# Exact bf16 quantised product, residual sum on GpSimd, routing search ahead of shared steps, five scatters per six gathers

## The chip, the cores and the metric

The kernel runs on one core of a Trainium2 chip. Its engines are TensorE (PE, with its weight loads as PEld), VectorE (DVE), ScalarE (ACT), GpSimd (POOL) and SyncE (SP), each with its own instruction queue, in order; they meet only through semaphores. The metric is device time in microseconds of one execution; several executions of each kernel are compared.

## The reference

Five stages follow each other on activations of 8 batches x 288 rows x 256 features. A token mixer makes 256 rows per batch, and 32 text rows are appended. Then come a linear attention with decay (8 heads), a quantised feed-forward product, an agent attention and a mixture of 8 experts, two per row, plus a shared gated network. The parts that matter here:

```python
h = h + _L0_ffn_ref(_layernorm(h, axis=-1), L0_ffn_weight)
...
    scale = jnp.clip(jnp.max(jnp.abs(...x)), 1e-05) / pos      # per row, pos = 7
    q = jnp.clip(jnp.round(x / scale), -neg, pos) * scale       # neg = 8
...
    tern = jnp.where(n > 0.5, 1.0, jnp.where(n < -0.5, -1.0, 0.0))
    q = tern * scale                                            # scale per output feature
...
    return jnp.einsum('bsi,oi->bso', xq, wq)                    # x @ Hadamard before it
...
    scores = jax.nn.softmax((xf @ gate_w.T), axis=-1)
    top_vals, top_idx = jax.lax.top_k(scores, K)                # K = 2 of 8 experts
...
    z = jnp.einsum('te,ted->td', w_dense, eo)
    z = z + _gated_mlp(xf, Ws1, Ws2)
```

The quantised activations are integers from -8 to 7 and the ternary weights are -1, 0 and 1; both are exact in bf16.

## The kernel before

The 2304 rows lie in SBUF as 18 tiles of 128 rows in `hres`: two for each batch and two of text rows, four batches to a tile. A unit is the two tiles of a batch, or three where the text tile is complete (unit 3). The last batch is taken as three units of one tile each (`parts`).

**Attention and FFN** (`attention_and_ffn`). Each engine runs a loop over steps b = -2 to 7, in which batch n = b + 1 is projected, batch b is scored, weighed and written out, and unit u = b - 1 goes through the FFN. The order in each queue is written out by hand. On PE the end of a step is: `projections(n)`, whose last part is `ternary(u)` (line 1126), first output tile, `denominators`, first scores, `spread_out(n)` (line 1018), second output tile. `spread_out` writes banks 2 to 5 of PSUM, and banks 2 and 3 hold the FFN rows of unit u, so it waits for `h2_done` of that unit. On DVE the end of a step is: `add(u)` (line 1512), which adds the FFN rows times their scale to `hres`; `rows_sums(b + 3)`, the statistics of a later batch; `invert(n)` (line 1418), whose reciprocal `spread_out` waits for; `mask(n, 0)`; `divide(n)`. On POOL it is: two products for the denominators (line 1708), then `rows_root(b + 3)` (lines 616 and 619), the power and the shift made from those statistics. In `ternary` each product runs twice, with the high and the low half of the scaled ternary weights. `ffn_split` (lines 1469 to 1478), at b = 0 on DVE, scales the weights by `wrow` and splits them.

**Mixture** (`mixture`). First come normed rows, gate scores and the shared network, steps `shared_hidden(k)` on PE, k = 0 to 17, three per group of three tiles, each followed by a silu on ACT and `gated(k)` on DVE, and `shared_output(b)` on PE, taken into `hres` by `take(b)` on DVE. Among these DVE picks two experts (`top_two`), PE counts (`count`), DVE numbers the rows (`slots`) and makes a table of which row belongs to which block (`block_of_row`, line 2624), and six one-hot tables (`one_hot`, line 2629); POOL (`tile_part`, line 2811) and ACT (`row_part`) make factors from the block table; PE finds the source of each place by products (`find`, line 2297), and `sources` and `expert_of_block` on DVE make the indices. Then 43 blocks of 128 rows pass through their expert: POOL gathers rows (line 2816), PE transposes them (`turn_rows`, line 2311), multiplies (`hidden`, `second`, line 2340), ACT copies out, POOL scatters (line 2824). A gather may start when its buffer was turned (`e_turned`); there are NX = 4 gather buffers and NY = 4 output buffers, and the scatter of block j - 8 follows the gather of block j. Behind the last scatter SP fetches the rows back, and DVE combines them, with the last two groups of the shared network between.

## Time and profile before

| | |
|---|---|
| three executions | 627.95 us median (625.04 to 628.0) |
| profiled execution | 625.87 us, span 624.1 us, granted clock 0.937 |
| PE busy | 549.2 us, 88% of the span |
| DVE busy | 408.5 us, 65% |
| ACT busy | 279.2 us, 45% |
| POOL busy | 228.6 us, 37% |

```profile
PE   5899948799999999999999776798897999999983
DVE  2498975758788887898888866645674332222166
POOL 2367781501121211212112115751014777777300
PEclk9999967889999999999999987679998999999977
```

Each digit is the busy share of one fortieth of the span, 15.6 us, in tenths, and PEclk is TensorE's granted clock in tenths of 2.4 GHz. The token mixer ends near 92 us, attention and FFN near 382 us, the preparation of the mixture near 480 us, the block loop near 587 us. In the order of time a row is: start, duration (of a run of equal instructions, as one), engine, line, operation, output and inputs, shapes, count, and in brackets the idle time before it with what ended it. The chain of waits is followed back from the last instruction.

### The profile page before, as it was taken

How to read it: one execution, taken by the hardware profiler on the slowest of the kernel's cores; microseconds unless marked ns; L12 is line 12 of the kernel's file. 1: busy time of each engine (PE TensorE's matmuls, PEld its weight loads, DVE VectorE, ACT ScalarE, POOL GpSimd, SP SyncE). 2: the span in 40 equal slices, each digit the busy share in tenths (PEclk: the TensorE clock that was granted, in tenths of full speed). 3: DMA queues.
4: the chain of work that ended last, by engine and by line, in shares of the span. 5: the costliest groups of instructions: out<-in, count | busy, mean ns of one | idle time of the engine just before them, and what ended most of it. 6: DMA issues, size and time to landing. Idle time of an engine off the chain costs nothing. (4 is left out here: it accounts for less than half of the span.)

```text
span 624.1 us, 11683 instructions
## 1 busy us (share of the span) xinstructions
PE 549.2 (88%) x4038; PEld 475.5 (76%) x4038; DVE 408.5 (65%) x1034; ACT 279.2 (45%) x590; POOL 228.6 (37%) x342
## 2 busy tenths in 40 slices
PE   5899948799999999999999776798897999999983
PEld 4799837688898989898988553566786999988862
DVE  2498975758788887898888866645674332222166
ACT  1543334525455565565564343736311555554300
POOL 2367781501121211212112115751014777777300
PEclk9999967889999999999999987679998999999977
DMA  6312113000000000000000703202001333333267
GB/s 220 99 51 68 34 52 101 1 1 2 2 1 2 2 1 2 2 1 2 3 1 1 254 1 103 75 27 77 1 2 50 101 104 102 103 103 109 97 202 216
DMA packets 27444, 37.03 MB, mean 59 GB/s; under 512 B 4541, under 2 KB 22782, under 8 KB 27390
## 3 DMA queue, kind: packets, MB, share of 16 engines
q1 hardware_dynamic: 23166, 24.78, 12.9%
q0 software_dynamic: 4224, 11.54, 6.0%
q8 instruction: 33, 0.54, 0.4%
q14 instruction: 21, 0.17, 0.1%
HBM read 25.95 MB, written 10.35 MB: 58 GB/s over the span
## 5 line engine op out<-in xcount | busy, mean ns | idle before, releaser
L2747 DVE TENSOR_TENSOR w1raw<-ps,w1raw 128x192 f32<-128x192 f32 x43 | 15.4, 358 | 69.0 <-ACT w1raw L2527 69.0
L670 PE MATMUL ps<-b_x_hi,wa_hi 128*128 128x288 f32 x192 | 57.7, 301 | 0.5 <-PEq L104 0.5
L671 PE MATMUL ps<-b_x_lo,wa_hi 128*128 128x288 f32 x192 | 57.3, 298 | 0.0
L672 PE MATMUL ps<-b_x_hi,wa_lo 128*128 128x288 f32 x192 | 57.1, 297 | 0.0
L1641 POOL TENSOR_TENSOR c_rstd<-c_ve,mhalf 128x2 f32<-128x2 f32 (+2 forms) x20 | 13.5, 676 | 112.4 <-DVE c_ve L564 112.4
L2816 POOL DMA_INDIRECT kv<-x_rows,r_src_i x43 | 41.8, 972 | 27.1 <-issue 10.4
L1708 POOL TENSOR_TENSOR w1raw<-w1raw 128x288 f32<-128x288 f32 x16 | 16.6, 1057 | 80.5 <-DVE w1raw L1399 80.5
L2340 PE MATMUL ps<-w,w1raw 96*128 x172 | 44.6, 381 | 1.3 <-ACT w1raw L2539 1.3
L1393 DVE TENSOR_TENSOR w1raw<-ps,decay 128x960 f32<-128x960 f32 x32 | 36.8, 1151 | 7.8 <-PE ps L1036 6.0
L1036 PE MATMUL ps<-w1raw 64*128 64x160 f32 (+2 forms) x384 | 38.3, 342 | 0.9 <-DVE w1raw L1424 0.9
L670 PEld LDWEIGHTS ps<-b_x_hi,wa_hi 128*128 128x128 f32 x192 | 36.6, 191 | 1.3 <-issue 0.9
L1036 PEld LDWEIGHTS ps<-w1raw 64*128 64x128 f32 x384 | 32.1, 198 | 6.8 <-DVE w1raw L1424 1.1
L671 PEld LDWEIGHTS ps<-b_x_lo,wa_hi 128*128 128x128 f32 x192 | 36.7, 191 | 0.4
L672 PEld LDWEIGHTS ps<-b_x_hi,wa_lo 128*128 128x128 f32 x192 | 36.7, 191 | 0.0
L1399 DVE SCALAR_TENSOR_TENSOR w1raw<-b_ex,w1raw 128x576 f32<-128x576 f32 x32 | 25.1, 784 | 14.6 <-ACT w1raw L1219 14.3
L284 PE MATMUL ps<-a_nk,a_ewt 128*128 128x256 f32 (+1 forms) x128 | 32.4, 400 | 2.5 <-ACT a_eq L362 2.5
L670 PE MATMUL ps<-w_hi,f_w 128*128 x86 | 32.7, 380 | 0.8 <-DVE f_w L2657 0.8
L1261 ACT ACTIVATE c_xn<-hres,c_shift,c_rstd 128x256 f32<-128x256 f32 x18 | 9.9, 594 | 51.4 <-POOL c_shift L1650 51.4
L2340 PEld LDWEIGHTS ps<-w,w1raw 96*128 96x128 f32 x172 | 29.3, 189 | 4.4 <-issue 2.1
L670 PE MATMUL ps<-d_x,w_hi 128*128 128x384 f32 x72 | 26.8, 372 | 5.3 <-DVE x L2572 5.3
L1052 PE MATMUL ps<-w1raw,b_v 128*64 128x288 f32 (+1 forms) x256 | 30.4, 363 | 1.0 <-DVE b_yt L1379 0.4
L1215 ACT ACTIVATE b_ex<-ps 128x576 f32<-128x576 f32 x32 | 20.9, 654 | 22.3 <-PE ps L672 22.3
(390 smaller groups left out, 1626.5 us busy)
## 6 DMA issues: line engine op xcount, KB each, us to landing
d_x<-y_rows SPq DMA_DIRECT2D x18, 256.0 KB, 4.1
w1raw<-in_W_t SPq DMA_DIRECT2D x8, 384.0 KB, 6.2
x_rows<-w1raw SPq DMA_DIRECT2D x6, 384.0 KB, 2.6
a_xt<-in_x_t SPq DMA_DIRECT2D x8, 256.0 KB, 3.5
a_xfl<-in_x_flat SPq DMA_DIRECT2D x8, 256.0 KB, 2.8
out<-hres SPq DMA_DIRECT2D x16, 128.0 KB, 3.9
w<-in_W_t SPq DMA_DIRECT2D x8, 192.0 KB, 4.5
w1raw<-in_Ws_t SPq DMA_DIRECT2D x1, 768.0 KB, 9.9
```

The lines of the kernel that those rows point to most:

```text
L284: mm = nc.tensor.matmul(ps[:, 4 + part, t * D:(t + 1) * D], ewt[:, s, t * P:(t + 1) * P], nk[:, b % 2, s, part * D:(part + 1) * D], start= ...
L670: nc.tensor.matmul(out, x_hi, w_hi, start=start, stop=False)
L671: nc.tensor.matmul(out, x_hi, w_lo, start=False, stop=False)
L672: return nc.tensor.matmul(out, x_lo, w_hi, start=False, stop=stop)
L1036: mm = nc.tensor.matmul(ps[:, bank(j) + r, col:col + n], held[rows, keys], qk[rows, NP + j, T - n:T], start=True, stop=True)
L1052: mm = nc.tensor.matmul(ps[DK * r:DK * r + DK, 6 + j % 2, T - n:T], rows[:, h * DK:(h + 1) * DK], a[:, j % 2, r, col:col + n], start=s == ...
L1215: nc.scalar.activation(ex[:, i % 2], ps[:, group(i):group(i) + 2, 0:T], ACT.Exp)
L1393: nc.vector.tensor_tensor(a[:, j % 2], ps[:, bank(j):bank(j) + 2, 0:AW], g["decay"][:, 2 * j:2 * j + 2, :], ALU.mult).then_inc(masked, 1)
L1399: nc.vector.scalar_tensor_tensor(out=qk[:, qk_tiles(i), 0:T], in0=ex[:, i % 2], scalar=1.0, in1=qk[:, qk_tiles(i), 0:T], op0=ALU.min, op1= ...
L1708: nc.gpsimd.tensor_tensor(z[:, j, :], z[:, j, :], qk[:, NP + j, 0:T], ALU.mult).then_inc(qz_done, 1)
L2340: mm = nc.tensor.matmul(ps[:, 6 + u, 0:D], e_ht[:, u, k, :], w2[:, k, bass.ds(e, 1), :].rearrange("p a f -> p (a f)"), start=k == 0, stop= ...
L2816: pool.indirect_dma_start(xg[j % NX], None, x_rows, bass.IndirectOffsetOnAxis(ap=src_i[:, j:j + 1], axis=0)).then_inc(gathered[j % NX], 16)
```

## The change

The ternary weights stay unscaled, in bf16, and so do the quantised activations: one product in place of two. The scale of the output features (`wrow`) is applied by DVE with the row scale, into `qm`; POOL then adds `qm` to `hres` (`add_unit`), behind `rows_root(b + 3)` in its queue. For the last three tiles DVE adds itself (`add_part`). `scaled_rows` waits for the sums of the unit before, since both use `qm`. In the mixture `count` moves in front of `shared_hidden(7)`, `find` in front of `shared_output(2)`, and on DVE the one-hot tables follow the block table, with `take(1)` and `gated(10)` behind the indices. The block loop has 6 gather buffers and 14 output buffers, and scatters start later, five for every six gathers, with the rest at the end.

```diff
-        q_t = sb("c_q_t", [P, NT * D], F32R)
+        q_t = sb("c_q_t", [P, NT * D], BF16)
...
-        had, tw_hi, tw_lo = (g["ffw"][:, i] for i in range(3))
+        had = g["ffw"][:, 0]
+        tern_t = sb("b_tern_t", [P, FC, D], BF16)
+        wrow = sb("b_wrow", [P, D])
...
                 if b == 0:
-                    pe.wait_ge(rows_read, 2)
+                    pe.wait_ge(rows_read, 3)
...
-                pe.wait_ge(tern_ready, 1)
+                pe.wait_ge(prep, 5)
...
-                        for k, w in enumerate((tw_hi, tw_lo)):
-                            mm = nc.tensor.matmul(tile_rows(u)[:, t, :], of_unit(q_t, u)[:, fc, t * P:(t + 1) * P],
-                                                  w[:, fc, :], start=fc + k == 0, stop=fc + k == 2)
+                        mm = nc.tensor.matmul(tile_rows(u)[:, t, :], of_unit(q_t, u)[:, fc, t * P:(t + 1) * P],
+                                              tern_t[:, fc, :], start=fc == 0, stop=fc == FC - 1)
...
             def scaled_rows(u):
                 act.wait_ge(inv_done, u + 1)
+                ge(act, h2_done, whole_units(u))
...
             def ffn_split():
                 nc.vector.tensor_copy(had, hraw)
-                dve.wait_ge(rows_read, 2)
-                dve.wait_ge(ternt_ready, 1)
-                step = Steps(dve, ternt_ready, 1)
-                step(nc.vector.tensor_tensor(tern_t, tern_t, wrow.rearrange(
-                    "p (a f) -> p a f", a=1).to_broadcast([P, FC, D]), ALU.mult))
-                step(nc.vector.tensor_copy(tw_hi, tern_t))
-                nc.vector.tensor_tensor(tw_lo, tern_t, tw_hi.bitcast(F32), ALU.subtract)
+                dve.wait_ge(rows_read, 3)
...
             def add(u):
                 dve.wait_ge(ff_done, u + 1)
-                for t, i in enumerate(unit(u)):
-                    r = hres[:, i, :]
-                    last = nc.vector.scalar_tensor_tensor(out=r, in0=tile_rows(u)[:, t, :],
-                                                          scalar=xsc[:, slots(u)][:, t:t + 1], in1=r,
-                                                          op0=ALU.mult, op1=ALU.add)
-                last.then_inc(h2_done, 1)
+                for t in range(len(unit(u))):
+                    last = nc.vector.scalar_tensor_tensor(out=qm[:, slots(u)][:, t, :], in0=tile_rows(u)[:, t, :],
+                                                          scalar=xsc[:, slots(u)][:, t:t + 1], in1=wrow[:],
+                                                          op0=ALU.mult, op1=ALU.mult)
+                last.then_inc(scaled_back, 1)
+
+            def add_part(u):
+                dve.wait_ge(scaled_back, u + 1)
+                r = hres[:, unit(u)[0], :]
+                nc.vector.tensor_tensor(r, qm[:, slots(u)][:, 0, :], r, ALU.add).then_inc(h2_done, 1)
...
             for u in parts:
                 add(u)
+                add_part(u)
                 agent_norm_sums(u)
...
+            def add_unit(u):
+                pool.wait_ge(scaled_back, u + 1)
+                r = hres[:, 2 * u:2 * u + 2, :]
+                last = nc.gpsimd.tensor_tensor(r, qm[:, 0:2, :], r, ALU.add)
+                if ends(u):
+                    r = hres[:, text_tile(u), :]
+                    last = nc.gpsimd.tensor_tensor(r, qm[:, 2, :], r, ALU.add)
+                last.then_inc(h2_done, 1)
...
                 if 2 <= b + 3 < B:
                     rows_root(nc, g, pool, b + 3)
+                if is_unit(u):
+                    add_unit(u)
...
-        NX, NY, NG = 4, 4, 5
-        LAG = 8
+        NX, NY, NG = 6, 14, 5
+        GROUP = NY // 2
+        LAG = 10
...
-        y_stored = [sem(f"f_y_stored{u}") for u in range(NY)]
+        y_stored = [sem(f"f_y_stored{u}") for u in range(2)]
...
             shared_hidden(6)
+            count()
             shared_hidden(7)
-            count()
             shared_hidden(8)
             shared_output(1)
             shared_hidden(9)
             shared_hidden(10)
+            find()
             shared_output(2)
-            find()
             shared_hidden(11)
...
-                    ge(act, y_stored[u], 16 * ((j - 2) // NY))
+                    ge(act, y_stored[u // GROUP], 16 * GROUP * ((j - 2) // NY))
...
             block_of_row()
-            take(1)
-            gated(9)
-            gated(10)
             for part in range(6):
                 one_hot(part)
+            gated(9)
             sources()
             expert_of_block()
+            take(1)
+            gated(10)
             take(2)
             gated(11)
...
+            def scattered(j):
+
+                return max(0, (j - LAG + 1) * 5 // 6)
...
-            for j in range(NB + LAG):
-                if j < NB:
-                    gather(j)
-                if j >= LAG:
-                    scatter(j - LAG)
+            for j in range(NB):
+                gather(j)
+                for n in range(scattered(j - 1), scattered(j)):
+                    scatter(n)
+            for n in range(scattered(NB - 1), NB):
+                scatter(n)
```

## Rows read from the trace of the kernel before

**Rows 1.** Stretches: length, busy PE, PEld, DVE, ACT, POOL, granted clock, DMA share, GB/s.

```profile
215.00:250.00 35.00, 34.76 (x356) 30.92 (x352) 29.04 (x71) 17.98 (x33) 5.97 (x11) 1.00 0.00 1
...
473.00:476.00 3.00, 2.34 (x6) 1.92 (x7) 0.61 (x2) 0.00 (x0) 1.36 (x2) 0.66 0.37 117
```

**Rows 2.** Order of time, routing stage, all engines.

```profile
451.90 0.45 PE L670 MATMUL ps<-d_x,w_hi 128*128 128x384 f32 x1 [2.22 <-DVE x L2572]
...
457.98 2.79 POOL L2811 TENSOR_TENSOR w1raw<-w1raw,r_tile_no 128x1548 bf16<-128x1548 bf16 x1 [30.29 <-DVE w1raw L2624]
...
461.10 4.05 PE L2278 MATMUL ps<-ws,x 128*128 128x256 f32 x18
...
461.83 5.29 DVE L2629 TENSOR_TENSOR x<-w1raw,r_row 128x768 bf16<-128x768 f32 x6
...
469.72 1.15 POOL L2816 DMA_INDIRECT kv<-x_rows,r_src_i  x1 [8.96 <-DVE r_src_i L2648]
...
471.97 0.21 DVE L2638 CAST r_bex_i<-r_bex 128x43 uint32<-128x43 f32 x1
...
473.66 1.84 PE L2278 MATMUL ps<-ws,x 128*128 128x256 f32 x4 [3.00 <-DVE d_ht_last L2572]
...
479.34 0.60 PE L2311 MATMUL ps<-ident,kv 128*128 128x128 f32 x4
```

**Rows 3.** Chain of waits in order of time, block loop: start, us, what.

```profile
485.08 0.87 PE ps L2340 x4
...
541.76 0.88 PE ps L2340 x4
```

**Rows 4.** Order of time, end of the block loop.

```profile
561.28 0.99 POOL L2824 DMA_INDIRECT y_rows<-kv,r_dst_i  x1 [0.30 <-issue]
...
583.34 1.12 PE L2340 MATMUL ps<-w,w1raw 96*128 x4 [0.60 <-ACT w1raw L2539]
```

**Rows 5.** Order of time on PE, 205 to 222 us: start, us, engine, line, operation.

```profile
207.09 1.11 PE L1126 MATMUL ps<-f_w,c_q_t 128*128 128x256 f32 x8
...
211.31 1.13 PE L1018 MATMUL ps<-b_rd,b_spread 32*128 32x72 f32 x32
```

**Rows 6.** Order of time on PE, the bf16 search products.

```profile
464.99 1.85 PE L2297 MATMUL ps<-x,w1raw 128*86 128x128 bf16 x30
```

**Rows 7.** Order of time, the same step, DVE and POOL.

```profile
208.24 0.88 DVE L1512 SCALAR_TENSOR_TENSOR hres<-ps,c_xsc,hres 128x256 f32<-128x256 f32 x2 [0.65 <-PE ps L1126]
...
211.22 0.20 POOL L619 TENSOR_TENSOR b_shift<-b_nmu,b_rstd 128x2 f32<-128x2 f32 x1
```

**Rows 8.** Groups by form, POOL, 0 to 75 us: count, busy, mean ns, idle before.

```profile
L495 POOL TENSOR_TENSOR a_hn<-a_hn,a_lng 128x512 f32<-128x512 f32 x5 | 6.4, 1272 | 1.7 <-ACT a_hn L368 1.7
```

**Rows 9.** Order of time, PE and POOL, at spread_out of batches 2 and 5.

```profile
181.70 1.13 PE L1018 MATMUL ps<-b_rd,b_spread 32*128 32x72 f32 x32 [0.24 <-issue]
...
181.87 0.19 POOL L619 TENSOR_TENSOR b_shift<-b_nmu,b_rstd 128x3 f32<-128x3 f32 x1
...
275.02 1.13 PE L1018 MATMUL ps<-b_rd,b_spread 32*128 32x72 f32 x32 [0.22 <-issue]
...
275.03 0.20 POOL L619 TENSOR_TENSOR b_shift<-b_nmu,b_rstd 128x2 f32<-128x2 f32 x1
```

**Rows 10.** Order of time, DVE and PE, at spread_out of batch 1.

```profile
149.52 0.69 DVE L1476 TENSOR_TENSOR f_w<-c_xn,f_w 128x512 fp32r<-128x512 f32 x1
...
152.35 1.13 PE L1018 MATMUL ps<-b_rd,b_spread 32*128 32x72 f32 x32 [1.15 <-DVE b_rd L1418]
```

**Rows 11.** Groups by form, DVE, 60 to 385 us.

```profile
L1441 DVE TENSOR_TENSOR hres<-ps,hres 128x256 f32<-128x256 f32 x2 | 0.8, 409 | 1.0 <-PE ps L672 1.0
```

**Rows 12.** Order of time, DVE and POOL, 203 to 208 us.

```profile
203.99 0.73 DVE L1399 SCALAR_TENSOR_TENSOR w1raw<-b_ex,w1raw 128x576 f32<-128x576 f32 x1
...
204.81 2.10 POOL L1708 TENSOR_TENSOR w1raw<-w1raw 128x288 f32<-128x288 f32 x2 [8.42 <-DVE w1raw L1399]
...
205.12 1.12 DVE L1399 SCALAR_TENSOR_TENSOR w1raw<-b_ex,w1raw 128x576 f32<-128x576 f32 x1 [0.39 <-ACT w1raw L1219]
```

More of the change, by code:

```diff
@@ L792, in attention_and_ffn @@
         pool_prep = sem("b_pool_prep")
-        tern_ready = sem("b_tern_ready")
+        scaled_back = sem("b_scaled_back")
         tern_turned = sem("b_tern_turned")
         rows_read = sem("b_rows_read")
-        ternt_ready = sem("b_ternt_ready")
         kv_in = sem("c_kv_in")
@@ L1095, in turn_unit @@
                 if u == 0:
-                    pe.wait_ge(rows_read, 2)
+                    pe.wait_ge(rows_read, 3)
                 for fc in range(FC):
@@ L1330, in _ @@
                     act.wait_ge(tern_turned, 1)
-                    nc.scalar.copy(tern_t, ps[:, 2, :].bitcast(BF16)[:, 0:FC * D].rearrange(
-                        "p (c f) -> p c f", c=FC)).then_inc(ternt_ready, 1)
+                    nc.scalar.copy(tern_t[:], ps[:, 2, :].bitcast(BF16)[:, 0:FC * D].rearrange(
+                        "p (c f) -> p c f", c=FC)).then_inc(rows_read, 1)
                     act.wait_ge(tern_turned, 2)
-                    nc.scalar.copy(wrow, ps[:, 3, 0:D]).then_inc(rows_read, 1)
+                    nc.scalar.copy(wrow[:], ps[:, 3, 0:D]).then_inc(rows_read, 1)
                     nc.scalar.copy(ub[:], ps[:, 3, D:2 * D]).then_inc(rows_read, 1)
@@ L1461, in ffn_weights @@
                                                           in1=tneg[:, c, :], op0=ALU.is_gt, op1=ALU.subtract)
-                last.then_inc(tern_ready, 1)
+                last.then_inc(prep, 1)
                 for c in range(FC):
@@ L2121, in mixture @@
         xg = [tiles[:, u, :] for u in range(NX)]
-        yo = [tiles[:, NX, :], tiles[:, NX + 1, :], g["e"][1]["junk"][:, 1, :], g["ub"][:]]
+        yo = [old[:, 2 * NC * TP + u * D:2 * NC * TP + (u + 1) * D] for u in range(9)]
+        yo += [g["e"][1]["junk"][:, u, :] for u in range(4)] + [g["ub"][:]]
         split = g["ffw"][:].rearrange("p a c d -> p (a c) d")
@@ L2206, in fetch @@
                 sp.dma_start(yg[:, i % NG], rows[:, i]).then_inc(fetched[i % NG], 16)
-            for u in range(NY):
-                sp.wait_ge(y_stored[u], 16 * ((NB - u + NY - 1) // NY))
+            for u in range(2):
+                sp.wait_ge(y_stored[u], 16 * sum(j // GROUP % 2 == u for j in range(NB)))
             for i in range(NG):
@@ L2824, in scatter @@
                 pool.indirect_dma_start(y_rows, bass.IndirectOffsetOnAxis(ap=dst_i[:, j:j + 1], axis=0),
-                                        yo[j % NY], None).then_inc(y_stored[j % NY], 16)
+                                        yo[j % NY], None).then_inc(y_stored[j // GROUP % 2], 16)
+            def scattered(j):
+                return max(0, (j - LAG + 1) * 5 // 6)
             def lo_w1(n):
```

2 lines of the change are left out of this document (removed).

## The prediction

> **What bounds the kernel now.** I read the busy times by stage first, then the chain of waits, then the order of time around each edited line. In the attention stage TensorE (PE) is busy 34.76 of 35 us [rows 1], so there a product taken away is time taken away, and a wait put into PE's queue is time added. In the routing stage (about 440 to 480 us) PE and VectorE (DVE) take turns waiting: PE idles 2.22 us for gated step 7 and 3.00 us for gated step 11 [rows 2]. In the block loop PE steps at (541.76 - 485.08) / 24 = 2.36 us a block [rows 3], while GpSimd (POOL) needs 0.99 + 0.30 us for a scatter [rows 4] and about as much for a gather, 2.57 a block; from about 542 us that chain runs over POOL. The reader should see three limits: PE, the PE-DVE hand-overs, and late in the loop POOL.
>
> **Bf16 product.** Eight products of 256 columns take 1.11 us [rows 5], with a last one of about 0.28, so they are 0.12 apart. Four remain. The nearest bf16 row is 30 products of 128 columns in 1.85 us, 0.06 apart [rows 6], so I take 0.11 at 256 columns. A unit of two tiles saves 8 x 0.12 - 4 x 0.11 = 0.5 us of PE, the unit of three 0.7. If the bf16 form is no denser (0.12 apart) it saves 0.48; if its spacing were doubled, nothing. The ScalarE copy before it keeps its size: nothing.
>
> **The sum moved to POOL.** DVE still makes one pass per tile of the same shape (0.88 us for two [rows 7]): it writes qm instead of hres. New is POOL's add of 512 columns; the nearest rows are the same form and width at 1.27 us [rows 8], and half of that, 0.64, more for the third tile of unit 3. But h2_done now comes from POOL, and spread_out of batch n waits for h2_done of unit n - 2, the one of this very step. In POOL's queue add_unit stands behind rows_root of batch n + 2, which itself waits for statistics that DVE makes after add. (Unit u is the two or three 128-row tiles of batch u, batch n the one whose spread_out is meant.) In the step shown, POOL ends shift at 211.42 [rows 7] and PE starts spread_out at 211.31 without idling [rows 5]. With the product 0.5 earlier (DVE waited 0.65 for it, so it moves by the whole 0.48) POOL ends shift at 210.94, the add at 212.2, and PE goes on at about 212.3: 1.0 later than before, instead of 0.5 earlier. Batch 4 has the same pattern, 1.0. Batch 2, whose root has three tiles: 182.06 - 0.48 + 1.27 + 0.1 = 182.97 against 181.70 [rows 9], +1.3. Batch 5, whose unit has three tiles: 275.23 - 0.34 + 1.27 + 0.64 + 0.1 = 276.9 against 275.02 [rows 9], +1.9 (DVE has less waiting to give there, so I take half of the 0.7, 0.34, for its shift). Behind spread_out in PE's queue stand the second output tile and the next batch's scores, and DVE's divide waits for it, so nothing hides this. Batches 6 and 7 have no rows_root in front; the add fits, and the gain there is 0 to 0.48 each, I take 0.25 in all since DVE runs behind PE in one of them. Together +4.95. The price per add could be as little as a half (if a second pass shares its start-up) or 1.5 times as much if VectorE disturbs it: -2.6 to +2.5 in all.
>
> **Wait on h2_done in scaled_rows, rows_read 3, prep 5.** The unit before is added 20 us earlier; the other two are the same events under other names. Nothing; they would cost something only if POOL fell a whole step behind.
>
> **Weights split dropped.** At batch 1 two casts and a multiplication (0.69 us [rows 10]) leave DVE in front of the reciprocal for which spread_out idled 1.15 us [rows 10]. They are worth more than that together, so PE is the next bound: -1.15 (0 to -1.15).
>
> **The last units.** Unit 6 ends on PE: -0.4. For the three single tiles DVE carries a further pass each in a serial chain of add, statistics and rows: the nearest is a sum of the same width at 0.41 [rows 11], both operands in SBUF here, so 0.35 to 0.45: +1.1. Attention and FFN: 4.95 - 1.15 - 0.4 + 1.1 = +4.5.
>
> **Routing search moved forward.** count() comes in front of shared step 7, so gated step 7 no longer waits for the nine numbering steps behind it; I give the whole 2.22 us idle [rows 2] less a rounding, 2.15. The block table then ends at 455.8 instead of 457.98, and the six one-hots (5.29 us [rows 2], 461.83 before) begin at once: 461.1. But POOL's tile_part (2.79 us [rows 2]) now lies beside them instead of beside work in PSUM. Where both engines read two SBUF operands, a DVE pass of 0.73 takes 1.12 beside a POOL sum, just as long as the first of the two POOL sums runs on [rows 12]. So the cost is between 0 (no exclusion) and 2.79; I take nearly all, 2.7, as that row shows waiting and not a shared rate. The Trainium skill says the same of this place (SBUF — State Buffer, section SBUF: two separate sides): a DVE pass with two SBUF inputs and a GpSimd pass that reads SBUF lock each other out for a whole instruction. By that rule, which these rows bear out, moving the table beside the one-hots gives back most of what it wins.
>
> One-hots then end at 463.8; source and gated step 9 follow, and the first gather starts at about 467 instead of 469.72. That alone shortens nothing, since PE reaches the block loop at 479.34, late. What decides is PE: shared_output(2) now waits for take(1), which stands behind sources and expert_of_block: expert_of_block ended 2.46 us after the first gather began [rows 2], and two tiles of take(1) are 0.75 more, so 470.1. Then 18 products 3.8 (4.05 with the tail of the last), shared step 11 2.1 (12 products of 384 columns, an estimate from the 0.12 of 256 columns), its gated step 0.9, 18 products 3.8: 480.7 against 479.34 [rows 2], +1.4. And PE has almost nothing from 459 to 470. After 3.00 us idle the granted clock of 473 to 476 us was 0.66, so at the lower of its two levels (1.2 GHz) for part of it [rows 1]; that last output took 5.7 us instead of 3.8 [rows 2]. This slow stretch stays, only earlier, and the sum above has none yet: +1.6 to +1.9. I take 1.6. Front: +3.0; bounds -1.3 (+1.4 less the 2.7 of the exclusion, and no slow stretch) and +4.
>
> **Block loop.** Six gather buffers and six gathers per five scatters need 11 x 1.285 / 6 = 2.356 us a block, just under PE's 2.36, and 16 scatters are left over; POOL issues the last at about 583 if nothing holds it, so it waits for PE's last block. PE then steps at 2.36 to the end: its second-to-last output comes at 485.08 + 41 x 2.36 = 581.9 or earlier, against 583.34 [rows 4]. The last steps have no hidden product and are shorter: 1.4 to 2.2, I take 1.9. The tail behind the last scatter holds the same work and moves as a whole. The 14 output buffers are there to let scatters lag; no wait on them ends last.
>
> **Sum.** +4.5 + 3.0 - 1.9 = +5.6. The profiled execution has 625.87 us (span 624.1), so 631.5. The four known times (627.95, 625.04, 628.0, 625.87) have a mean of 626.7, 0.8 above the profiled one, and the median of the three is 627.95; I forecast 632.3.
>
> **Rivals.**
> 1. *The front costs nothing*: DVE and POOL overlap freely and the clock stays up. For it: a 2.22 us idle at 449.7 was followed by a normal product [rows 2]. Then the front is -1.3: 625.87 + 4.5 - 1.3 - 1.9 = 627.2, with the 0.8 628.0. Chance 0.22.
> 2. *The clock falls in attention*: each new idle of 1.5 to 2.8 us ends in a slow stretch of 1.9 us. Against it PE is full on both sides. Three of the four: +5.7, 638. Chance 0.13. The Trainium skill (TensorE: Matmul & The Clock Gate, What's actually happening) says that the slow state is the default and activity releases it; the second of rows 1 shows such a fall after 3.00 us idle.
> 3. *The add is covered, and the kernel is faster*: POOL's sum ends before PE gets to spread_out. The price is then a gain of 0.5 at batches 2 to 4 and 0.7 at 5: attention -2.9. It decides if the sum takes under about 0.1 us beyond rows_root, or goes ahead of it. With the front at +3.0 that is 625.87 - 2.9 + 3.0 - 1.9 + 0.8 = 624.9, with the front at -1.3 620.6. Against: 1.27 [rows 8] and the order of the queue. Chance 0.10.
> 4. *The change doesn't do what it says*: bf16 products are as dear as the eight: 0.5 to 0.7 back at each of five units, +2.9, 635.2. Chance 0.05.
>
> **Numbers.** The forecast has 0.50. Same means within 0.5%, about what a measurement of this kernel can tell from no change, 3.1 us. Faster: half of rival 3 and a little of 1, 0.07. Same: the rest of 3, 0.20 of 1, and 0.07 of the forecast's low end, 0.32. Slower: 0.61. The range 626.5 to 637.5 leaves out rival 3 and half of 2.
>
> **What would show it.** spread_out of batches 2 to 5 with 1.5 to 2.8 us idle, released by POOL's sum; that of batch 1 without its 1.15; one-hots of the first three together about 2.7 us longer than 2.65; the first gather near 467 and the first row transpose of the loop near 482, both plus the shift before them; no POOL-paced chain after the 24th block. I am wrong if spread_out is released by DVE, or if the loop starts earlier relative to the one-hots than I say.

## The result

The changed kernel takes 632.4 us (median of four runs, 631.8 to 632.6) against 627.0 us of the kernel before (four runs, 625.0 to 628.0) beside it: a ratio of 1.0088 with a 95% interval of 1.0058 to 1.0118. The forecast was 632.3 us. Later, in the last set of runs, the same pair gave 1.0107 (1.0063 to 1.0151). The change is slower by 0.9 to 1.1%, which is the amount that was forecast. That the total fits so well is partly luck: several of the terms behind it were off by 1 to 3.4 us and offset each other, and this part is mostly about them.

Span and busy times of the page of the changed kernel:

```profile
span 630.0 us, 11617 instructions
PE 547.3 (87%) x4002; PEld 470.9 (75%) x4002; DVE 410.2 (65%) x1034; ACT 278.7 (44%) x590; POOL 237.7 (38%) x350
```

PE has lost only 1.9 us of busy time to the cheaper product, DVE has gained 1.7 and POOL 9.1 us. None of this says why the span grew by 5.9 us; the order of time does.

**Attention.** The changed kernel at spread_out of batch 2 (columns: start, us, engine, line, operation, out<-in, count, idle time before it and its releaser):

```profile
178.61 0.88 DVE L1504 SCALAR_TENSOR_TENSOR c_qm<-ps,c_xsc,b_wrow 128x256 f32<-128x256 f32 x2 [0.16 <-PE ps L1124]
...
181.18 0.88 POOL L616 TENSOR_TENSOR b_rstd<-b_ve,mhalf 128x3 f32<-128x3 f32 x1 [3.41 <-DVE b_ve L564]
...
182.28 1.27 POOL L1661 TENSOR_TENSOR hres<-c_qm,hres 128x512 f32<-128x512 f32 x1
...
183.70 1.13 PE L1017 MATMUL ps<-b_rd,b_spread 32*128 32x72 f32 x32 [1.65 <-POOL hres L1661]
```

DVE's scaled copy is done at 179.5 us. POOL sits idle for 3.41 us, but the instruction at the head of its queue is rows_root, which waits for statistics that DVE makes behind that copy; so the sum starts at 182.28 and PE, which needs nothing of the sum but its event, waits 1.65 us for it. Before, the same spread_out began without such a wait [rows 9]. Batches 3 and 4, and batch 5 with its third tile:

```profile
214.28 1.13 PE L1017 MATMUL ps<-b_rd,b_spread 32*128 32x72 f32 x32 [1.11 <-POOL hres L1661]
245.70 1.13 PE L1017 MATMUL ps<-b_rd,b_spread 32*128 32x72 f32 x32 [1.10 <-POOL hres L1661]
...
278.68 1.27 POOL L1661 TENSOR_TENSOR hres<-c_qm,hres 128x512 f32<-128x512 f32 x1
...
279.90 0.73 POOL L1664 TENSOR_TENSOR hres<-c_qm,hres 128x256 f32<-128x256 f32 x1
280.77 1.42 PE L1017 MATMUL ps<-b_rd,b_spread 32*128 32x72 f32 x32 [2.62 <-POOL hres L1664]
```

The last of these takes 1.42 us and not 1.13. Stretches of the same trace around it (length, busy PE, PEld, DVE, ACT, POOL, granted clock, DMA share, GB/s):

```profile
278.00:281.00 3.00, 0.38 (x14) 0.30 (x12) 1.43 (x2) 2.08 (x4) 2.55 (x4) 1.00 0.00 0
281.00:284.00 3.00, 3.00 (x41) 2.87 (x38) 1.42 (x2) 0.00 (x0) 0.00 (x0) 0.58 0.02 5
```

Behind the longest of the waits TensorE was granted 0.58 of its full clock for 3 us, mostly its lower level (1.2 GHz). Behind the three shorter ones spread_out takes its usual 1.13 us.

The product itself is as forecast, four matmuls in 0.61 us, one spacing of 0.11 us:

```profile
209.09 0.61 PE L1124 MATMUL ps<-b_tern_t,c_q_t 128*128 128x256 bf16 x4
```

**Routing.** The changed kernel, all engines (everything is about 8.4 us later than before when this stage begins: gated step 5 at 447.0 us instead of 438.6):

```profile
464.20 7.88 DVE L2640 TENSOR_TENSOR x<-w1raw,r_row 128x768 bf16<-128x768 f32 x6
464.36 3.43 POOL L2822 TENSOR_TENSOR w1raw<-w1raw,r_tile_no 128x1548 bf16<-128x1548 bf16 x1 [28.32 <-DVE w1raw L2635]
...
474.68 1.15 POOL L2827 DMA_INDIRECT kv<-x_rows,r_src_i  x1 [6.88 <-DVE r_src_i L2659]
...
477.02 1.08 DVE L2590 TENSOR_TENSOR hres<-ps,hres 128x256 f32<-128x256 f32 x3
...
477.92 6.55 PE L2289 MATMUL ps<-ws,x 128*128 128x256 f32 x18 [4.45 <-DVE hres L2590]
...
491.25 0.60 PE L2322 MATMUL ps<-ident,kv 128*128 128x128 f32 x4
```

The six one-hots take 7.88 us instead of 5.29 and tile_part 3.43 instead of 2.79 [rows 2]. The first gather is issued 3.4 us earlier than before relative to gated step 5, and nothing comes of it: PE waits 4.45 us for take(1) (L2590), which DVE now reaches last, and turn_rows(0), the first work of the block loop, comes 3.6 us later.

**Block loop.** PE's outputs of single blocks late in the loop, in the kernel before:

```profile
568.49 1.03 PE L2340 MATMUL ps<-w,w1raw 96*128 x4
...
571.26 0.44 PE L2311 MATMUL ps<-ident,kv 128*128 128x128 f32 x2 [0.47 <-DMA kv<-x_rows,r_src_i]
571.53 1.05 PE L2340 MATMUL ps<-w,w1raw 96*128 x4
```

The same in the changed kernel:

```profile
584.16 1.03 PE L2351 MATMUL ps<-w,w1raw 96*128 x4
586.53 1.03 PE L2351 MATMUL ps<-w,w1raw 96*128 x4
```

In the kernel before POOL went from one issue to the next without a wait from 544 to 580 us [rows 4], and PE then waited for gathers that POOL issued late; its outputs came 3.04 and 2.85 us apart there (571.53 - 568.49, 574.38 - 571.53). In the changed kernel they stay 2.36 us apart to 586.53 and come closer after it. (At its last scatter POOL waits for its output rows in either kernel, 1.05 us before and 0.97 here, so the very end of its queue shows no difference.)

### The profile page after: what moved, and what is told of

The parts are those of the page before. It is cut to its first block and busy times, and to the rows that moved or that the text cites. A ratio compares the mean times of both kernels' runs of the same rounds, so it can differ in the third digit from the quotient of the medians.

```text
span 630.0 us, 11617 instructions
## 1 busy us (share of the span) xinstructions
PE 547.3 (87%) x4002; PEld 470.9 (75%) x4002; DVE 410.2 (65%) x1034; ACT 278.7 (44%) x590; POOL 237.7 (38%) x350
## 5 line engine op out<-in xcount | busy, mean ns | idle before, releaser
L2289 PE MATMUL ps<-ws,x 128*128 128x256 f32 x90 | 24.3, 417 | 8.1 <-DVE hres L2590 4.5
L2835 POOL DMA_INDIRECT y_rows<-x,r_dst_i x28 | 27.6, 984 | 9.2 <-issue 6.7
```

What stands on the lines that cost most here:

```text
L2289: mm = nc.tensor.matmul(ps[:, 6 + t // 2, (t % 2) * D:(t % 2) * D + D], s_ht(b, i)[:, t * P:t * P + P], ws2[:, i, :], start=i == 0, stop=i ...
L2835: pool.indirect_dma_start(y_rows, bass.IndirectOffsetOnAxis(ap=dst_i[:, j:j + 1], axis=0), yo[j % NY], None).then_inc(y_stored[j // GROUP ...
```

## Where the time went, stage by stage

Two traces of each kernel are needed for this, since TensorE's clock doesn't fall in the same places in every execution. Each kernel of the experiments below has one trace, and the two kernels of the case have two (the second ones are experiments of their own). Every number here is the difference of two starts in one trace, in us. The marks are: the start of spread_out of batch 1 and of batch 7, ScalarE's first cast of the mixture stage, gated step 5, turn_rows(0), gated step 12 (the first behind the block loop), and the end of the span.

```
kernel                  to b1   b1-b7  b7-mix  mix-g5  g5-turn  turn-g12  g12-end   span
before                  152.3   180.8   49.6    55.9    40.7     109.3     35.5    624.1
before, again           151.5   180.8   52.4    52.3    40.8     109.4     35.4    622.6
changed                 153.1   187.0   53.1    53.8    44.3     106.6     32.1    630.0
changed, again          152.8   187.0   53.1    53.9    44.4     106.6     31.6    629.3
ffn_only                152.8   187.0   53.0    54.2    40.8     109.2     35.4    632.4
front_only              152.2   180.8   50.2    51.9    44.0     109.3     35.4    623.8
loop_only               153.5   180.8   51.9    52.5    40.8     106.7     31.7    617.9
bank_free_early         151.4   179.2   56.4    52.6    43.7     106.7     31.6    621.6
sum_before_root         151.4   179.4   53.2    54.2    44.3     106.6     31.9    621.1
product_twice           151.0   180.9   52.1    53.7    44.3     106.7     33.5    622.2
take_first              152.9   187.0   53.0    53.7    40.5     106.8     33.1    627.0
tile_after_hots         153.1   186.9   53.1    54.2    47.5     106.8     31.8    633.5
old_routing_bank_free   152.3   179.1   53.2    54.0    40.7     106.7     35.1    621.1
last_sums_on_pool       152.0   179.1   55.7    56.1    40.5     106.7     31.7    621.7
```

Read down a column. Batches 1 to 7 come out at 180.8 in every kernel without the new product, at 187.0 in every kernel with it as changed, at 179.1 to 179.4 with its wait mended: within 0.3 us in fourteen traces. (The one with the product made twice is at 180.9.) The routing (g5-turn) and the loop (turn-g12) repeat as well, between kernels with the same code there, within 0.7 and 0.3. The other columns do not: b7-mix differs by up to 3.4 and mix-g5 by up to 4.2 us between kernels whose code there is the same. In those stages PE has gaps of 1 to 3 us, and its clock goes up and down. Two of these columns follow the clock closely:

- mix-g5: the mean granted clock of the stretch is 0.76 in the two traces that take 55.9 and 56.1 us, and 0.80 to 0.87 in the other twelve, which take 51.9 to 54.2 us. The first trace of the kernel before is one of the two slow ones, so the 2.1 us by which the changed kernel is shorter here are not its doing.
- g12-end: `shared_output(4)`, 18 products, takes 4.15 us in the seven traces with 31.6 to 32.1 us, 4.91 and 5.66 in those with 33.5 and 33.1, and 6.70 to 7.16 in the five with 35.1 to 35.5. So most of the difference of 3.5 us is whether TensorE has its full clock there.

## The experiments

**Which part costs what.** The change falls into three parts that can be made alone; each of the next three kernels is the kernel before with one of them.

```diff
-                        for k, w in enumerate((tw_hi, tw_lo)):
-                            mm = nc.tensor.matmul(tile_rows(u)[:, t, :], of_unit(q_t, u)[:, fc, t * P:(t + 1) * P],
-                                                  w[:, fc, :], start=fc + k == 0, stop=fc + k == 2)
+                        mm = nc.tensor.matmul(tile_rows(u)[:, t, :], of_unit(q_t, u)[:, fc, t * P:(t + 1) * P],
+                                              tern_t[:, fc, :], start=fc == 0, stop=fc == FC - 1)
...
+                if is_unit(u):
+                    add_unit(u)
```

> The kernel before with the quantised feed-forward product in one bf16 matmul and the residual sum on POOL, and nothing of the routing or of the block loop changed. Theory (the sum behind POOL's root sets the end): the starts of spread_out of batches 2 to 5 show growing shifts of about +2, +3, +4 and +5.8 us against before, gated(5) comes about 8.4 us later and the whole is +8 (about 635 us against 627), since the tail behind the block loop gains nothing here. Rival (attention is worth the +5.6 us seen at the end of the full change, the rest being a shift of the clock's phase that any kernel gives back): about 632.5 us with the tail's shared_output(4) near 4.2 us. If the wait were hidden by other work: 627.

Measured: 632.9 us against 624.1, ratio 1.0139 (1.0077 to 1.0202), +8.7 us by the ratio. The waits are those of the changed kernel (1.66 us at batch 2, and 2.62 us at batch 5 with a slow spread_out behind it):

```profile
280.55 1.50 PE L1017 MATMUL ps<-b_rd,b_spread 32*128 32x72 f32 x32 [2.62 <-POOL hres L1664]
```

The first theory stands. By the medians this part alone costs more than the whole change; its interval holds 1.0088 too.

```diff
             shared_hidden(6)
+            count()
             shared_hidden(7)
-            count()
...
+            find()
             shared_output(2)
-            find()
```

> The kernel before with only the order of the routing stage changed: count in front of shared_hidden(7), find in front of shared_output(2), the six one-hots directly behind block_of_row. Theory: the six one-hots take 7.9 us instead of 5.3, since POOL's tile_part lies beside them, and TensorE waits about 4.4 us for them; turn_rows(0) comes about 3 us later, so about 630 us. Rival (the move costs nothing because the first gather comes 3 us earlier): 627. Rival (a gain as the stage is rid of two rounds of waits): 625.

Measured: 628.4 against 624.1, 1.0064 (1.0031 to 1.0097), +4.0 us; g5-turn is 44.0, +3.3 us. One-hots (7.88 us) and the wait are those of the changed kernel:

```profile
466.13 6.17 PE L2278 MATMUL ps<-ws,x 128*128 128x256 f32 x18 [4.52 <-DVE hres L2579]
```

```diff
-        NX, NY, NG = 4, 4, 5
+        NX, NY, NG = 6, 14, 5
...
-            for j in range(NB + LAG):
...
+            for j in range(NB):
+                gather(j)
+                for n in range(scattered(j - 1), scattered(j)):
+                    scatter(n)
```

> The kernel before with only the block loop's buffers and the five scatters per six gathers. Theory: the loop is no longer paced by POOL's last scatters, its last silu comes 2 us earlier, and the last scatter lands earlier, so that the fetches behind the loop are issued back to back, TensorE keeps its full clock (1.00) in the tail and shared_output(4) takes about 4.2 us and not 6.7: in all -5 us, about 622. Rival (the tail's clock depends on where the stages before it fell in time and not on this change): -2 us, about 625, with shared_output(4) still near 6.7 us.

Measured: 620.2 against 624.1, 0.9947 (0.9917 to 0.9978), -3.3 us by the ratio. In its trace the loop is 2.6 us and the part behind it 3.8 us shorter than in the kernel before: -6.4 together, more than the ratio bears out (-5.2 to -1.4 us). So this pair of traces shows more than the kernel gains in general; which of the two parts varies, the ratio can't tell. The three parts add up to +9.4 us by their ratios and the whole change to +5.5 or +6.7, which their intervals allow.

**What PE waits for in attention.** PE needs the banks of the product, which are free as soon as DVE has copied them. The sum on POOL reads SBUF. So the wait can be put on the copy, without anything being taken away that order needs:

```diff
-                ge(pe, h2_done, b - 1)
+                ge(pe, scaled_back, b - 1)
...
-                pe.wait_ge(h2_done, b)
+                pe.wait_ge(scaled_back, b)
```

> The changed kernel with one thing different: in spread_out and output_text TensorE waits for the product rows to be read out of their banks (VectorE's scaled copy) and not for the sum of POOL behind it. Theory: the idle times in front of spread_out of batches 2 to 5 (1.65, 1.11, 1.10 and 2.62 us) go away, the clock does not fall at batch 5, and the end comes 4.95 + 1.3 = about 6 us earlier than in the changed kernel: about 626 us. Rival (TensorE then waits for VectorE's next step or for the row sums instead): 630 to 632, with an idle time of about 1 us in the same places put down to DVE.

```profile
180.25 1.13 PE L1017 MATMUL ps<-b_rd,b_spread 32*128 32x72 f32 x32
...
180.55 1.28 POOL L1661 TENSOR_TENSOR hres<-c_qm,hres 128x512 f32<-128x512 f32 x1
...
272.76 1.13 PE L1017 MATMUL ps<-b_rd,b_spread 32*128 32x72 f32 x32 [0.36 <-issue]
```

PE has begun before POOL's sum has, and at batch 5 spread_out has its full clock again. Batches 1 to 7 take 179.2 us, 7.8 less than in the changed kernel and 1.6 less than before. The ratio to before is 1.0011 (0.9978 to 1.0044); the changed kernel had 1.0088 and 1.0107. So 7.8 us go from this stretch and 5 to 6 from the end. In its trace some are lost again at once, b7-mix is 56.4 and not 53.1 us. Stretches in it, bank_free_early and then the changed kernel:

```profile
360.00:375.00 15.00, 12.03 (x54) 8.37 (x52) 6.65 (x30) 3.92 (x9) 1.18 (x4) 0.50 0.00 0
```

```profile
360.00:375.00 15.00, 11.56 (x84) 8.86 (x82) 11.02 (x56) 4.58 (x12) 4.42 (x9) 0.89 0.31 115
```

PE is about as busy in both, at half its full clock in the first. (The windows lie at different places of the code, since the changed kernel is 9.6 us later here, so the counts of matmuls can't be compared.)

The other way to the same end is the order of POOL's queue:

```diff
+                if is_unit(u):
+                    add_unit(u)
                 if 2 <= b + 3 < B:
                     rows_root(nc, g, pool, b + 3)
-                if is_unit(u):
-                    add_unit(u)
```

> The changed kernel with the order of two steps of POOL's queue turned round: the residual sum of unit b-1 in front of rows_root of batch b+3, TensorE still waiting for the sum. Theory (most of the wait is the sum's own 1.27 us behind VectorE's scaled copy, and some is the wait behind rows_root): the starts of spread_out still slip, but by less than the +1.22, +0.97, +0.98 and +1.80 us of the changed kernel, and no idle time is put down to rows_root; the end is 2 to 5 us earlier than in the changed kernel, a ratio to before of about 1.003. Rival (the place in the queue is the whole cause): no idle time at all in front of spread_out, and the same time as with the banks freed early, ratio 1.001. Rival (the place in the queue does nothing): 1.009.

```profile
176.93 0.88 DVE L1504 SCALAR_TENSOR_TENSOR c_qm<-ps,c_xsc,b_wrow 128x256 f32<-128x256 f32 x2 [0.16 <-PE ps L1124]
177.88 1.29 POOL L1661 TENSOR_TENSOR hres<-c_qm,hres 128x512 f32<-128x512 f32 x1 [1.80 <-DVE c_qm L1504]
...
179.49 0.88 POOL L616 TENSOR_TENSOR b_rstd<-b_ve,mhalf 128x3 f32<-128x3 f32 x1 [0.32 <-DVE b_ve L564]
180.30 1.13 PE L1017 MATMUL ps<-b_rd,b_spread 32*128 32x72 f32 x32
```

The same sum, as long as before, ends at 179.2, in time that POOL spent idle, and still before rows_root could start. 623.3 against 624.6, ratio 0.998 (0.996 to 1.0001), batches 1 to 7 in 179.4 us. My theory here (part of the wait is the sum's own length) falls, the first rival stands: the place in the queue is the whole cause of the waits for POOL. At batch 5 PE still idles 0.58 us, and what ends that is DVE's reciprocal.

**What the cheaper product is worth.** As sum_before_root, with the product's matmuls made twice into the same bank.

```diff
+                    for fc in range(FC):
+                        mm = nc.tensor.matmul(tile_rows(u)[:, t, :], of_unit(q_t, u)[:, fc, t * P:(t + 1) * P],
+                                              tern_t[:, fc, :], start=fc == 0, stop=fc == FC - 1)
```

> As sum_before_root (the sum of the residual in front of rows_root in POOL's queue), with every bf16 product issued twice into the same bank, so that TensorE's product of a tile has four matmuls again, as in the kernel before; the output is the same. Theory (the bf16 product is what brings the starts of spread_out 0.3 us a batch ahead of before, and it is lost again behind batch 7 as TensorE, with less to do, is granted its lower clock earlier): the starts of spread_out of batches 2 to 7 fall back by 0.2 to 0.4 us a batch, some 2 us at batch 7, the stretch from batch 7's spread_out to the last tiles is about 2 us shorter than in sum_before_root, and the end is the same within 1 us, ratio 0.998. Rival (the product is on TensorE's path all the way): the end comes 2.5 to 3 us later, ratio 1.002.

```profile
175.81 0.39 PE L1124 MATMUL ps<-b_tern_t,c_q_t 128*128 128x256 bf16 x2
```

Batches 1 to 7 take 180.9 us, to 0.1 us what the kernel before takes, so four matmuls fewer a unit are worth 1.5 us over six batches, 0.25 each, where the matmuls themselves, 0.11 us apart, take 0.44. At batch 5 DVE's reciprocal ends PE's wait in both kernels (0.58 us without the second product, 0.47 with it); where the rest of the difference goes is not shown. The ratio is 0.9975 (0.9945 to 1.0006), no worse than 0.998 without the second product. So those 1.5 us don't reach the end; b7-mix was 1.1 us shorter here than in sum_before_root. I had expected 2. One trace of each can't say how much of it is chance, and that the lower clock comes earlier because PE has less to do is not shown.

**The routing stage.** First DVE's order: take(1) back in front of the one-hots.

```diff
             block_of_row()
+            take(1)
             for part in range(6):
                 one_hot(part)
             gated(9)
             sources()
             expert_of_block()
-            take(1)
             gated(10)
```

> The changed kernel with VectorE's take(1) put back in front of the six one-hots (it was moved behind sources and expert_of_block), and gated(10) behind expert_of_block. Theory: TensorE's 4.45 us of idle time in front of shared_output(2) is a wait for take(1), now behind the one-hots in VectorE's queue; with take(1) first it goes down to 1 or 2 us, part of the one-hots lies behind tile_part and they get shorter than 7.9 us; the first gather is issued up to 1 us later, and turn_rows(0) comes 2 to 3.5 us earlier against gated(7) than in the changed kernel, ratio to before about 1.004. Rival (the one-hots themselves, made slower by POOL, are the cause): TensorE waits the same time in find instead, and turn_rows(0) stays within 0.7 us of the changed kernel, ratio 1.009.

```profile
463.78 1.08 DVE L2590 TENSOR_TENSOR hres<-ps,hres 128x256 f32<-128x256 f32 x3
463.94 2.79 POOL L2822 TENSOR_TENSOR w1raw<-w1raw,r_tile_no 128x1548 bf16<-128x1548 bf16 x1 [28.30 <-DVE w1raw L2635]
464.78 7.10 DVE L2640 TENSOR_TENSOR x<-w1raw,r_row 128x768 bf16<-128x768 f32 x6
...
473.32 6.99 PE L2289 MATMUL ps<-ws,x 128*128 128x256 f32 x18
```

PE goes on at 473.32 without a wait over 1 us, g5-turn is 40.5 us, 3.8 less than in the changed kernel and 0.2 less than before, and the first gather is 0.5 us later against gated step 5 than in the changed kernel. Ratio 1.0028 (1.0001 to 1.0055). The place of take(1) is the whole price of the routing part. The other half of my expectation holds too: tile_part keeps its 2.79 us beside take(1), which reads PSUM, and the first one-hot waits for it: 464.78 + 7.10 = 471.88, and 463.94 + 2.79 + six one-hots of 0.88 is 472.0.

Second, the one-hots and tile_part apart: POOL waits for the last one-hot.

```diff
-                pool.wait_ge(hot_done, 1)
+                pool.wait_ge(hot_done, 7)
```

> The changed kernel with POOL's tile_part waiting for the last of VectorE's six one-hots, so that the two no longer lie beside each other (this measures one thing, it is not meant to be faster). Theory (each keeps the other out of its memory port): the one-hots take 5.3 us as in the kernel before and not 7.9, 0.88 us each, and tile_part 2.8 us and not 3.4; find and the first gather come about 1.5 to 2 us later. Rival (the one-hots got slower because of TensorE's reads or because they are issued in one row): still 7 to 8 us.

```profile
464.56 5.29 DVE L2640 TENSOR_TENSOR x<-w1raw,r_row 128x768 bf16<-128x768 f32 x6
...
469.93 2.78 POOL L2822 TENSOR_TENSOR w1raw<-w1raw,r_tile_no 128x1548 bf16<-128x1548 bf16 x1 [33.51 <-DVE x L2640]
```

5.29 and 2.78 us, as in the kernel before; the theory stands. (The kernel as a whole took 635.2 us in its one run, since PE now waits 4.85 us for the table in front of find and 4.45 us for take(1) after it.) Side by side they end at 472.08 in the changed kernel: one one-hot of 0.88 to 465.08, then tile_part's 2.79, then five one-hots more give 472.3. The second one-hot of the changed kernel, alone, shows the wait:

```profile
465.07 3.54 DVE L2640 TENSOR_TENSOR x<-w1raw,r_row 128x768 bf16<-128x768 f32 x1
```

It takes 3.54 us where the others take 0.95 each (they overlap a little in the records, hence 0.88 from one to the next). So one waits for a whole instruction of the other; they don't share. By the Trainium skill (SBUF — State Buffer, section SBUF: two separate sides) whichever of the two comes first has the shared port pair to itself until its instruction ends; the runs agree, with 7.88 us side by side and 5.29 us apart.

**Putting the good parts together.** The new product with its banks freed early, the block loop of the change, and the routing in the order of before:

> What the first four runs point to: the bf16 product and POOL's sum with TensorE waiting for the scaled copy alone, the block loop of the change, and the routing stage in the order of the kernel before. Theory (the parts add up: attention -2.5 us at the last spread_out, routing 0, block loop -2, tail -3 to -4): ratio to before 0.988, about 7 us faster than before, and 3 us faster than the loop's change alone. Rival (attention's gain is lost again in the last three tiles, where VectorE has one instruction more for each): the same as the loop's change alone, ratio 0.995.

Measured: 620.5 against 624.6, 0.9942 (0.9912 to 0.9971). That is the rival: no better than the change of the loop alone (0.9947), though batches 1 to 7 are 1.7 us shorter. The twelve runs lie between 617.7 and 624.6 us. In its trace the clock fell behind the loop (0.50 of full, PE busy all the time):

```profile
595.00:600.00 5.00, 5.00 (x12) 4.01 (x13) 1.64 (x4) 0.00 (x0) 0.00 (x0) 0.50 0.96 317
```

What attention gives back in its last three tiles can be seen on DVE. The kernel before, and the changed kernel, the middle one of the three tiles each, with the next tile's start behind it for before:

```profile
376.50 0.48 DVE L1512 SCALAR_TENSOR_TENSOR hres<-ps,c_xsc,hres 128x256 f32<-128x256 f32 x1
...
377.82 0.47 DVE L1512 SCALAR_TENSOR_TENSOR hres<-ps,c_xsc,hres 128x256 f32<-128x256 f32 x1
```

```profile
385.82 0.47 DVE L1504 SCALAR_TENSOR_TENSOR c_qm<-ps,c_xsc,b_wrow 128x256 f32<-128x256 f32 x1
386.33 0.43 DVE L1512 TENSOR_TENSOR hres<-c_qm,hres 128x256 f32<-128x256 f32 x1
```

A tile every 1.32 us before, and now the second pass of 0.43 us with its hand-over comes on top; the next tile starts at 387.61, 1.79 us after this one. That is 0.47 us more for each of three, 1.4 us. In the last kernel POOL makes these sums too, and DVE's steps are interleaved:

```diff
-            for u in parts:
-                add(u)
-                add_part(u)
-                agent_norm_sums(u)
+            add(one)
+            add(two)
+            agent_norm_sums(one)
+            add(three)
+            agent_norm_sums(two)
+            agent_norm_sums(three)
```

> As old_routing_bank_free (bf16 product, banks freed by the scaled copy, the change's block loop, the routing order of before), but the sums of the last three tiles are POOL's as well and VectorE's steps are interleaved (copy one, copy two, sums one, copy three, sums two, sums three). Theory (the last tiles are paced by VectorE, 1.78 us a tile with the extra addition and 1.33 us in the kernel before): the last agents' sums of the attention stage come about 1 us earlier than with the additions on VectorE, ratio to before 0.992. Rival (POOL's 0.73 us and two more hand-overs for a tile take what VectorE is spared): the same, 0.994.

```profile
378.93 1.41 POOL L1667 TENSOR_TENSOR hres<-c_qm,hres 128x256 f32<-128x256 f32 x2 [15.82 <-DVE c_qm L1504]
379.69 0.43 DVE L556 BATCH_NORM_STATS2 c_stats<-hres 128x6 f32<-128x256 f32 x1 [0.45 <-POOL hres L1667]
```

Measured: 620.1 against 625.3, 0.9924 (0.9884 to 0.9963). It is the fastest kernel of the study, but its interval holds 0.9942 as well. DVE now waits 0.45 us for POOL: from the product of the last tile (378.60) to the mixture (386.78) it is 8.2 us, against 8.5 in sum_before_root and 7.0 before. Of the 1.4 us some 0.3 are won back, as the rival had it, and not the 1 us of the theory. (Its b7-mix of 55.7 us is long for another reason: from 360 to 375 us its clock was 0.50, as in bank_free_early.)

**Which of it repeats.** Both kernels once more on one chip.

> The changed kernel once more, on the chip on which the others run: a second trace of it and its ratio to before under the same conditions. Theory (the waits are the kernel's own, the place where TensorE's clock falls is only partly so): the four waits in front of spread_out are 1.65, 1.11, 1.10 and 2.6 us again and the clock falls again at batch 5; ratio 1.009. Rival (the clock's places differ from run to run by several us): the waits repeat and the stretches from batch 7 to gated(5) and behind the block loop come out over 2 us different.

```profile
280.44 1.43 PE L1017 MATMUL ps<-b_rd,b_spread 32*128 32x72 f32 x32 [2.62 <-POOL hres L1664]
```

The waits are the same to 0.01 us (1.66 at batch 2), the slow spread_out of batch 5 is there again (as in the other three kernels that have the 2.6 us wait, 1.39 to 1.50 us), and no stretch of the table moved by more than 0.5 us.

> The kernel before once more, for a second trace of it. Theory (the 2.40 us of idle time behind the block loop, and the low clock with shared_output(4) at 6.7 us that follow it, are the kernel's own and gone with the change of the loop): both are there again. Rival (the low clock there is a matter of where the clock's phase happens to stand): the idle time is there again and shared_output(4) takes 4 to 5 us.

The idle time behind the loop came in another shape (1.67 us ahead of shared_output(4) and not 2.40 us ahead of the hidden step), the low clock was there again, and g12-end was 35.4 us again. The kernel before, second trace, and the changed kernel in its own stretch behind the loop:

```profile
595.00:600.00 5.00, 3.43 (x8) 2.81 (x9) 3.24 (x8) 0.00 (x0) 0.00 (x0) 0.57 0.93 269
```

```profile
600.00:605.00 5.00, 3.92 (x23) 3.60 (x22) 2.81 (x7) 0.98 (x2) 0.00 (x0) 1.00 0.89 273
```

`shared_output(4)` takes 7.06 us in this second trace, 6.70 in the first, and 4.15 in the changed kernel. All four traces without the change of the loop have 35.4 or 35.5 us behind it. Of the ten with it, seven have 31.6 to 32.1, and three have 33.1, 33.5 and 35.1. So the gain of some 3.5 us behind the loop goes with that change most times and not always, and it is a matter of the clock. What makes the clock fall there is open. In front of `shared_output(4)` PE idles 2.9 us, in two pieces, in the four traces without the change of the loop, and 2.0 to 2.6 us in the ten with it; but among the ten the changed kernel kept its full clock behind 2.6 us, and old_routing_bank_free lost it behind 2.5.

## The prediction, point by point

By the two profiled executions the stages gave +0.8, +6.2, +3.5, -2.1, +3.6, -2.7 and -3.4 us, +5.9 in all; the forecast had -1.15, +4.95, +0.7, 0, +3.0, -1.9 and 0, +5.6. The errors are +1.9, +1.3, +2.8, -2.1, +0.6, -0.8 and -3.4 us, and they add up to 0.3. That they cancel is luck; the terms that came true by their own mechanism are the waits, the weights split, the routing and the kind of the loop's gain.

- **The waits of batches 2 to 5** were forecast at +1.3, +1.0, +1.0 and +1.9; the starts slipped by 1.22, 0.97, 0.98 and 1.80. Mechanism, place and size are right: the length of the sum from rows 8 (1.27 us, measured 1.27) and the order of POOL's queue. The half length of the third tile was 0.73 and not 0.64. (The sum for batch 2 comes to 182.95 and not 182.97.)
- **The slow stretch behind batch 5** was left out of the sum and given to rival 2, which had it behind three of four waits at 1.9 us. It came behind one, the longest, and cost 1.3 us (batches 5 to 6 take 30.38 us, before 29.07). The waits of 1.1 and 1.65 us did nothing of the kind. This term was mis-sized: 1.3 and not 0.
- **The weights split**, -1.15: right, and batch 1's spread_out begins without its wait. Between spread_out of batches 0 and 1 lie 30.0 us before and 28.9 with the new product where batch 0 began at the lower clock, and 29.0 and 27.8 where it did not. Yet in this pair of traces batch 1 comes 0.8 us later and not 1.15 earlier. Batch 0 begins 3.1 us later in the changed kernel: 1.2 us of that are there 22 us into the span, in code that is the same, and 2.0 come near 103 us, where TensorE's granted clock was still low (0.55 from 102 to 108 us, 1.00 in the kernel before). Batch 0 itself then runs at the full clock and gives 1.1 of it back. The kernel with the loop's change alone has the same step of 2 us near 103, so it is not the new product's. In the second pair batch 1 is 1.3 later, and the other kernels lie from -1.4 to +1.1 of the first trace of before.
- **The last units**, +0.7: the three passes cost 0.47 us each, 1.4 in all, and not 1.1; but b7-mix is 53.1 us with the change and 49.6 to 52.4 (four traces, mean 51.0) without, +2.1. The -0.4 of unit 6 doesn't show, and another 0.7 us are neither DVE's nor explained; with one or two traces of a kernel in a stretch that varies by 3 us, they may be chance.
- **From the mixture's start to gated step 5** the forecast had nothing, and no line there changed. The -2.1 us are the clock's: 0.76 granted in the first trace of before, 0.80 in the changed kernel.
- **Routing**, +3.0, measured +3.6. Step by step, less the 8.4 us of shift: the one-hots 7.88 us (forecast 8.0); the first gather 466.3 (467); PE's output behind take(1) from 469.5 (470.1); turn_rows(0) 482.8 (482.3). Mis-sized is the slow output: 6.55 us and not 5.4. Rival 1 is gone with it: the front is never free in this order. The reading of rows 12 that the 2.7 us rest on was rough (DVE's pass grew by 0.39 us, while POOL's first product ran on for 0.50), but what it was taken for, a whole instruction's wait, is what came.
- **Block loop**, -1.9, measured -2.7, and -2.5 to -2.8 in all ten traces with it: right in kind, too small by 0.8. The last four steps came 2.14, 2.15, 1.84 and 1.94 us apart and not 2.36, which the forecast named and gave too little.
- **The part behind the loop** was said to move as a whole. It did not: -3.4 us, and 2.55 of it are that TensorE kept its full clock in `shared_output(4)` (4.15 us for 6.70). This is the step that failed most, and no rival had it. The sum came out right since this and the -2.1 offset the slow stretch at batch 5, the last tiles and the start. How much of the 3.4 an average execution gains is open: by its ratio the loop's change as a whole is worth 1.4 to 5.2 us, and 2.7 of that are the loop.
- **Rival 3** (the sum is covered and the kernel faster) named its condition: that the sum "goes ahead of" rows_root. With that, sum_before_root came to 0.998 and bank_free_early to 1.0011 with the routing part in. The rival gave 624.9, against the 626.7 on which the forecast was built: 0.997, inside the interval of the first. With its condition met, the rival holds; but its gain of 0.5 us a batch was 0.25.
- **Rival 4** (bf16 as dear as the eight products) is out: 0.61 us for four.

## What to carry to other kernels

When a step moves to an idle engine, put it in that engine's queue at the point where its input is ready, and let each waiting engine wait for the event that it needs (the bank read, not the sum made from it): either of these small edits was worth 5 to 8 us here, where the faster product itself was worth 1.5 in its own stage and nothing that could be seen at the end. When a group of steps is pulled forward in a queue, look at what it is pulled past; the early gathers were worth nothing, and the one step that they overtook cost 3.6 us. And divide a span into stretches by marks that exist in every kernel: the three on which the readings here rest repeat to 0.2 us between two executions of a kernel, and show effects that lie within the 2 to 4 us by which the ratios here are uncertain.

## What the hardware showed that I had not expected

- TensorE's clock fell behind a wait of 2.6 us in attention (0.52 to 0.58 granted from 281 to 284 us) in each of the five traces that have it, and behind none of the waits of 1.1 and 1.65 us between work just as dense.
- A DVE step and a POOL step that both work in SBUF only wait for each other a whole instruction at a time, in both directions: POOL's table grew from 2.79 to 3.43 us behind one one-hot, and the second one-hot, 3.54 us instead of 0.95, waited for the rest of the table. With a DVE step that reads PSUM beside it, the table kept its 2.79 us.
- A POOL sum of 512 columns took 1.27 us in one instruction, and one of 256 columns 0.73, more than half.
